# GNN layer pair on one core: the split edge attributes go through one table of 128-row pairs instead of two tables, and the splitting is moved behind the second weight matrix

## The chip, the core and the metric

The kernel runs on one core of a Trainium2 chip. The metric is the device time in microseconds (us) of the whole program. Engines are named as in the profile: PE (TensorE matmul), PEld (its weight loads), DVE (VectorE), ACT (ScalarE), POOL (GpSimd) and SP (SyncE, which computes nothing here and issues most DMAs).

## The reference, cut to what matters

Two graph layers on 1250 nodes of width 512 and 20000 edges, each edge with 64 attributes. The part that the change is about is the second layer's edge product:

```python
edge_feat = jnp.concatenate([x[src], x[dst], edge_attr], axis=-1)   # 512 + 512 + 64
h = mish(edge_feat @ W1 + b1)
messages = mish(h @ W2 + b2)
agg = jax.ops.segment_sum(messages, dst, num_segments=x.shape[0])
```

Before it stands the first layer: an aggregation (`h + sum of neighbours`), a product with W1 (512 to 1024), batch norm, a product with W2 (1024 to 512), batch norm.

## The kernel before

**Stages.** Edges are counted into a node-by-node matrix with one-hot products (stage 1, to about 95 us of the trace). PE then forms the aggregation as a product with these counts (z0), the first product of layer one (`product_t` with MM_1), the second (`product_t` with MM_2), the transposes of the normalised nodes (`ht`), and the two node tables P and Q (`pq`, the products of layer two's W1 with the source and the target half). After that runs the loop over 79 edge pairs (a pair is two tiles of 128 edges, so 256 edges): POOL gathers P and Q rows per edge by indirect DMA, PE transposes them and adds the product with the edge attributes (`z1`), ACT and DVE form mish, PE forms `z2` and the segment sums. The final update and layer norm close the program.

**Split operands.** Every product is made of float32 operands split in a rounded high part and the remainder (`_HI`, `_LO`), three products in place of one. The weights and the edge attributes are split on the way: a high part by a cast, a low part by a subtraction.

**Edge attributes.** They are split once, stored in DRAM, and read back in the edge loop. 80 pairs are stored (79 and one of padding). SP loads raw attributes into `AT_RAW` (`load_raw`), POOL makes `AT_HI` and `AT_LO` (`attr_parts`, a cast L716 and a subtraction L721 of 128x256, 40 of each, one for two pairs), and SP stores both (`store_parts`, L510) into two tables `attr_high` and `attr_low`. A "double pair" below is two pairs, the unit of one cast: two pairs lie on the 128 partitions, 64 attributes each. A load brings two double pairs (256 KB), a store one double pair's high or low part (128 KB). In the edge loop each pair is read with two DMAs (L559), the high part onto partitions 0 to 63 of `AT_R` and the low part onto 64 to 127, so that one product with `WE` takes both.

**What sets the order.** Each engine works in the order of its own code and waits on semaphores; there is no scheduler. SP's order: W01 (layer one's W1), raw attributes and the first 6 of 20 split steps (12 double pairs), W02 once z0 is done (`z0_part`), steps 6 to 13, then after the first product (`mm_done` MM_2) the rows of biases and layer two's W1 into `WA`, the other steps, the row of b2, and, after the second product (MM_PQ), W2 and the stores of table P. POOL's order: adds of h0 into x by DMA, split steps 0 to 5, the split of W02 (L736, L739), a memset (L741), split steps 6 to 19, then, after layer one's last batch norm (`bn_ready`), the eight low parts of layer two's W1 (L747), then the gathers. PE waits for the eight low parts of W02 (`w02_lo`) ahead of the second product and for the first four of L747 (`w1_lo`) ahead of `pq`. In between it issues products whose result nobody reads (`idle_products`, L890).

Of the kernel before, what the change touches and what calls it, by code (L numbers as in the profile page):

```python
# [26 lines left out]
P = 128  # L27
NODES, DIM, HID0, EDGE_DIM = 1250, 512, 1024, 64
# [65 lines left out]
FINAL = EDGE_PAIRS - 1  # L94
assert EDGE_TILES == 2 * FINAL + 1 and FINAL % 2 == 0
SLOTS = 4
ATTR_STEPS, ATTR_FIRST, ATTR_SECOND = PAIRS // 4, 6, 14
BLOCKS = 4

BW = -(-NODES // (2 * BLOCKS)) * 2  # L100
# [22 lines left out]
def gnn_kernel(nc, x, src_cols, dst_cols, dst_rows, edge_attr_t, eps, cols, rows, w01, w02,  # L123
               w1, w2, w3, w4, out):
    ctx = ExitStack()
    with ctx:
# [62 lines left out]
        XWORK_0, _ = sb("mish3_work_0", [P, 2, BW], at=iota_at)  # L189
        XWORK_1, _ = sb("mish3_work_1", [P, 2, BW], at=b2_at)  # L190
        XWORK = (XWORK_0[:, :, :], XWORK_1[:, :, :])
        AT_RAW, _ = sb("edge_attr", [P, 2, 2, PW])
        B2_ROW, _ = sb("b2_row", [P, 1, DIM], at=place[0] - 4 * 4 * PW)
        AT_HI, _ = sb("edge_attr_hi", [P, 2, PW], F32R)
        AT_LO, _ = sb("edge_attr_lo", [P, 2, PW], F32R)
        assert place[0] <= nc.sbuf_usable_end
# [168 lines left out]

        p_tab = nc.dram_tensor("p_table", [NP, DIM], F32)
        q_tab = nc.dram_tensor("q_table", [NP, DIM], F32)
        at_tabs = [nc.dram_tensor(f"attr_{n}", [PAIRS, EDGE_DIM, PW], F32) for n in ("high", "low")]
        r_tab = nc.dram_tensor("range_table", [GROUPS, R_WORDS], I32)

        def sem(name):
            return ctx.enter_context(nc.semaphore(name))
# [30 lines left out]
        z0_hi, z0_lo, h1_hi, h1_lo, ht_hi, ht_lo = (sem(n) for n in  # L403
            ("z0_hi_made", "z0_lo_made", "h1_hi_made", "h1_lo_made", "ht_hi_made", "ht_lo_made"))
        q_moved, p_stored, q_stored = sem("q_moved"), sem("p_stored"), sem("q_stored")
        attr_raw = [sem(f"attr_raw_in{j}") for j in range(2)]
        attr_stored = [[sem(f"attr_{n}_stored{j}") for j in range(2)] for n in ("high", "low")]
        attr_in = [sem(f"attr_in{j}") for j in range(SLOTS)]
        attr_hi, attr_lo = sem("attr_hi"), sem("attr_lo")

# [75 lines left out]
        def _(sp):  # L486
# [14 lines left out]
            def two_pairs(table, n, count):
                return table[bass.ds(2 * n, 2 * count), :, :].rearrange("(q o) p e -> (o p) q e", o=2)

            def load_raw(m, j):
                sp.dma_start(AT_RAW[:, j, :, :], two_pairs(edge_attr_t, 2 * m, 2)).then_inc(attr_raw[j], 16)

            def store_parts(n, j):
                for made, part, table, stored in ((attr_hi, AT_HI, at_tabs[0], attr_stored[0]), (attr_lo, AT_LO, at_tabs[1], attr_stored[1])):
                    sp.wait_ge(made, n + 1)
                    sp.dma_start(two_pairs(table, n, 1), part[:, j:j + 1, :].bitcast(F32)).then_inc(stored[j], 16)  # L510

            def split_step(m, j, more=True):

                for k in range(2):
                    store_parts(2 * m + k, k)
                if more:
                    load_raw(m + 2, j)

            def split_steps(first, end):

                with sp.Fori(first // 2, end // 2) as i:
                    for j in range(2):
                        split_step(2 * i + j, j)

            sp.wait_ge(counts_added, HALVES * GROUPS)
            for c in range(KD):
                sp.dma_start(WA0[:, c, :], w01[c * P:(c + 1) * P, :]).then_inc(w01_in, 16)
            for j in range(2):
                load_raw(j, j)
            split_steps(0, ATTR_FIRST)  # L530
            sp.wait_ge(z0_part, 2 * NT)
            for c in range(KD):
                sp.dma_start(WB[:, 2 * c:2 * c + 2, :], w02[2 * c * P:2 * (c + 1) * P, :].rearrange("(k p) n -> p k n", p=P)).then_inc(w02_in, 16)

            split_steps(ATTR_FIRST, ATTR_SECOND)
            sp.wait_ge(mm_done, MM_2)
            sp.dma_start(ROWS[:, :, :], rows.partition_broadcast(P)).then_inc(rows_in, 16)
            sp.dma_start(WA[:, :, :], w1[0:2 * DIM, :].rearrange("(k p) n -> p k n", p=P)).then_inc(w1_in, 16)
            split_steps(ATTR_SECOND, ATTR_STEPS - 2)
            for j in range(2):  # L540
                split_step(ATTR_STEPS - 2 + j, j, more=False)
            sp.dma_start(B2_ROW[:, :, :], rows[ROW_B2:ROW_B2 + 1, :].partition_broadcast(P)).then_inc(b2_in, 16)
            sp.wait_ge(mm_done, MM_PQ)
            sp.dma_start(W2_RAW, w2.rearrange("(k p) n -> p k n", p=P)).then_inc(split_in, 16)
# [5 lines left out]
                sp.dma_start(p_tab[nt * P:(nt + 1) * P, :], PST[:, nt, :]).then_inc(p_stored, 16)  # L550
            sp.dma_start(WA[:, 0:KD, :], w3[0:DIM, :].rearrange("(k p) n -> p k n", p=P)).then_inc(w3a_in, 16)
            sp.wait_ge(p_stored, TABLE_STORED)
            for stored in attr_stored:
                for j in range(2):
                    sp.wait_ge(stored[j], 16 * ATTR_STEPS)

            def attributes(s, j):
                for rows, table in ((slice(0, EDGE_DIM), at_tabs[0]), (slice(EDGE_DIM, P), at_tabs[1])):
                    sp.dma_start(AT_R[rows, j, :].bitcast(F32),  # L559
                                 table[bass.ds(s, 1), :, :].rearrange("o p e -> (o p) e")).then_inc(attr_in[j], 16)  # L560

            for s in range(SLOTS):
                attributes(s, s)
# [31 lines left out]
        def _(pool):  # L595
# [112 lines left out]
            def attr_parts(first, end):

                for m in range(first, end):  # L710
                    pool.wait_ge(attr_raw[m % 2], 16 * (m // 2 + 1))
                    for k in range(2):
                        if m > 0:
                            pool.wait_ge(attr_stored[0][k], 16 * m)
                            pool.wait_ge(attr_lo, 2 * m + k - 1)
                        nc.gpsimd.tensor_copy(AT_HI[:, k, :], AT_RAW[:, m % 2, k, :]).then_inc(attr_hi, 1)  # L716
                    for k in range(2):
                        pool.wait_ge(attr_hi, 2 * m + k + 1)
                        if m > 0:
                            pool.wait_ge(attr_stored[1][k], 16 * m)  # L720
                        nc.gpsimd.tensor_tensor(AT_LO[:, k, :], AT_RAW[:, m % 2, k, :], AT_HI[:, k, :].bitcast(F32),  # L721
                                                ALU.subtract).then_inc(attr_lo, 1)

            pool.wait_ge(counts_added, HALVES * GROUPS)
            pool.wait_ge(h0_hi, NT)
            for done, part in enumerate((H0_HI, H0_LO)):
                for nt in range(NT):
# [1 line left out]
                        pool.wait_ge(x_added, 16 * NT)  # L729
                        pool.wait_ge(h0_lo, NT)  # L730
                    nc.gpsimd.dma_start(X[:, nt, :], part[:, nt, :].bitcast(F32), accum_op=ALU.add).then_inc(x_added, 16)
            attr_parts(0, ATTR_FIRST)
            pool.wait_ge(x_added, 32 * NT)
            pool.wait_ge(w02_in, 16 * KD)
            for k in range(KH):
# [4 lines left out]

            nc.gpsimd.memset(T1[:, :, NW:NP], 0.0).then_inc(pool_const, 1)  # L741

            attr_parts(ATTR_FIRST, ATTR_STEPS)
            pool.wait_ge(bn_ready, KH + KD)
            for k in range(2 * KD):
                pool.wait_ge(w1_hi, k + 1)
# [101 lines left out]
        def _(pe):  # L848
# [336 lines left out]
            for b in range(BLOCKS):  # L1185
                for o in range(KD):
                    n = KD * b + o
                    if n == 2:
                        pe.wait_ge(q_moved, NT)
                    if n >= 4:  # L1190
                        pe.wait_ge(up_moved, n - 3)
                    u_terms(Z2[:, n % 4, 0:BW], W3A_HI, W3A_LO, HT_HI, HT_LO, o, b)
                    if n in Z1_BEHIND:
                        s = Z1_BEHIND.index(n)
                        z1(s, s, 64, 32)
            z2(0, 0, 0)
            for s in range(2, SLOTS):
                edge_step(s, s, 64, 32, None)
            with pe.Fori(1, EDGE_PAIRS // SLOTS) as i:
                for j in range(SLOTS):  # L1200
                    edge_step(SLOTS * i + j, j, 64 * (i + 1), 32 * (i + 1), 2 * i + (j - 4) // 2)
            for s in range(EDGE_PAIRS - EDGE_PAIRS % SLOTS, EDGE_PAIRS + 4):
                edge_step(s, s % SLOTS, 64 * (s // SLOTS) + 32 * tiles(s), 32 * (s // SLOTS + 1), (s - 4) // 2)


            idle_products(1, IDLE_AG)
# [1143 lines left out]
```

## Time and profile before

| | |
|---|---|
| median of 3 runs | 1104.29 us (1103.52 to 1104.88) |
| the profiled execution | 1104.29 us, its span 1102.5 us |
| PE busy | 1047.5 us, 95% of the span |
| DVE, ACT, POOL busy | 80%, 81%, 66% |
| software queue (POOL's DMAs) | 87.58 MB, 39.7% of the 16 DMA engines' span |
| hardware queue (SP's DMAs) | 49.32 MB, 13.9% |

The span is the profiled window; 1.8 us of the program's time lie outside it. Times in the rows are in us from the start of the span, and a share under "busy" counts an engine only while it computes: SP's DMA issues show in its own timeline (SPq), with the time that the issue took.

### The profile page before, as it was taken

The page shows a single profiled execution, that of the slowest core. Times are in us where ns is not written, and L with a number is a line of the kernel's source. Part 1 is how long each engine was busy: PE and PEld are TensorE (multiplying, and loading weights), DVE is VectorE, ACT ScalarE, POOL GpSimd, SP SyncE. Part 2 cuts the span into 40 slices and gives each one's busy share as a digit, 9 for nine tenths or more (in the row PEclk, how much of TensorE's full clock was granted, in tenths as well). Part 3 has the DMA queues.
Part 4 walks back from the last instruction along what each step waited for, and adds up shares of the span by engine and source line. Part 5 has one row for each costly group of instructions (what it writes and reads, how often), then busy time and mean ns, then how long its engine had stood idle before and what let it go on. Part 6 is the DMA issues. An engine that isn't in the chain of part 4 may idle for free. (4 is left out here: it accounts for less than half of the span.)

```text
span 1102.5 us, 18499 instructions
## 1 busy us (share of the span) xinstructions
PE 1047.5 (95%) x5603; PEld 866.0 (79%) x5604; DVE 878.4 (80%) x1504; ACT 896.3 (81%) x1119; POOL 723.2 (66%) x638
## 2 busy tenths in 40 slices
PE   3768999999999999999999999999999999999997
PEld 1226889998889888888888888888888888888796
DVE  7998536726425489889999999999998988989786
ACT  6985735624503799999999999999999999999584
POOL 6874438732155577777788788888877777760217
PEclk9969999999999999999999999999999999999999
DMA  2005962662266476666666766766666666661002
GB/s 105 8 1 132 181 223 68 202 237 59 77 229 115 96 175 154 149 147 139 141 140 136 136 141 144 141 134 139 142 137 140 143 137 138 140 127 39 1 1 94
DMA packets 79458, 137.43 MB, mean 125 GB/s; under 512 B 10731, under 2 KB 36588, under 8 KB 79286
## 3 DMA queue, kind: packets, MB, share of 16 engines
q0 software_dynamic: 38048, 87.58, 39.7%
q1 hardware_dynamic: 41366, 49.32, 13.9%
q8 instruction: 21, 0.34, 0.1%
q14 instruction: 23, 0.19, 0.1%
HBM read 113.33 MB, written 18.29 MB: 119 GB/s over the span
## 5 line engine op out<-in xcount | busy, mean ns | idle before, releaser
L766 POOL DMA_INDIRECT gather_pq<-q_table,dst x157 | 301.9, 1923 | 57.4 <-issue 47.5
L758 POOL DMA_INDIRECT gather_pq<-p_table,src x157 | 185.4, 1181 | 111.3 <-PE banks L1118 58.3
L1134 PE MATMUL banks<-w_lo,h_hi 128*128 128x512 f32 x620 | 244.2, 394 | 2.5 <-DVE banks L2137 2.1
L1135 PE MATMUL banks<-w_hi,h_hi 128*128 128x512 f32 x620 | 242.4, 391 | 0.0
L1139 PE MATMUL banks<-w_hi,h_lo 128*128 128x512 f32 x620 | 166.0, 390 | 0.0
L1134 PEld LDWEIGHTS banks<-w_lo,h_hi 128*128 128x128 f32 x620 | 116.3, 188 | 33.3 <-issue 6.4
L2108 DVE SCALAR_TENSOR_TENSOR h_full<-mish_work,banks 128x512 f32<-128x512 f32 (+1 forms) x154 | 98.4, 681 | 49.4 <-ACT mish_work L1444 47.5
L1139 PEld LDWEIGHTS banks<-w_hi,h_lo 128*128 128x128 f32 x620 | 116.4, 188 | 24.6
L1135 PEld LDWEIGHTS banks<-w_hi,h_hi 128*128 128x128 f32 x620 | 116.5, 188 | 21.5
L2133 DVE SCALAR_TENSOR_TENSOR message<-mish_work,banks 128x1024 f32<-128x1024 f32 x78 | 95.3, 1222 | 8.5 <-ACT mish_work L1468 0.6
L1111 PE MATMUL banks<-ident,gather_pq 128*128 128x128 f32 x628 | 97.7, 277 | 1.7 <-DMA gather_pq<-q_table,dst 0.5
L2147 DVE TENSOR_TENSOR message_lo<-message,message_hi 128x1024 fp32r<-128x1024 f32 x78 | 95.8, 1228 | 0.1
L1118 PE MATMUL banks<-edge_attr_parts,we_hi 128*128 128x256 f32 (+1 forms) x316 | 94.7, 322 | 0.0
L2122 DVE TENSOR_TENSOR h_lo<-h_full,h_hi 128x1024 fp32r<-128x1024 f32 (+1 forms) x77 | 93.1, 1210 | 0.0
L1111 PEld LDWEIGHTS banks<-ident,gather_pq 128*128 128x128 f32 x628 | 70.4, 140 | 26.6 <-DVE h_full L2108 21.8
L1468 ACT ACTIVATE mish_work<-mish_work 128x1024 f32<-128x1024 f32 (+1 forms) x79 | 83.5, 1057 | 2.5
L1436 ACT ACTIVATE mish_work<-mish_work 128x1024 f32<-128x1024 f32 (+1 forms) x77 | 81.4, 1057 | 2.4
L1440 ACT ACTIVATE mish_work<-mish_work 128x1024 f32<-128x1024 f32 (+1 forms) x77 | 81.3, 1056 | 2.4
L1464 ACT ACTIVATE mish_work<-mish_work 128x1024 f32<-128x1024 f32 (+1 forms) x79 | 83.0, 1050 | 0.1
L1460 ACT ACTIVATE mish_work<-mish_work 128x1024 f32<-128x1024 f32 (+1 forms) x79 | 82.4, 1043 | 0.1
L1118 PE MATMUL banks<-edge_attr_parts,we_lo 128*128 128x256 f32 (+1 forms) x316 | 81.7, 280 | 0.0
L1432 ACT ACTIVATE mish_work<-banks 128x1024 f32<-128x1024 f32 (+1 forms) x77 | 77.2, 1002 | 5.2 <-PE banks L1118 5.2
(272 smaller groups left out, 2674.9 us busy)
## 6 DMA issues: line engine op xcount, KB each, us to landing
edge_attr<-in_edge_attr_t SPq DMA_DIRECT2D x20, 256.0 KB, 2.9
attr_high<-edge_attr_hi SPq DMA_DIRECT2D x40, 128.0 KB, 2.1
attr_low<-edge_attr_lo SPq DMA_DIRECT2D x40, 128.0 KB, 1.8
edge_attr_parts<-attr_high SPq DMA_DIRECT2D x79, 64.0 KB, 2.6
edge_attr_parts<-attr_low SPq DMA_DIRECT2D x79, 64.0 KB, 3.3
x_nodes<-h_hi POOLq DMA_DIRECT2D x10, 256.0 KB, 14.9
x_nodes<-h_lo POOLq DMA_DIRECT2D x10, 256.0 KB, 7.9
p_table<-p_stage SPq DMA_DIRECT2D x10, 256.0 KB, 2.0
```

What stands on the lines that cost most here:

```text
L758: nc.gpsimd.indirect_dma_start(GP[:, 2 * j + k, :], None, p_tab[:, :], bass.IndirectOffsetOnAxis(ap=SRC[:, 2 * s + k:2 * s + k + 1], axis= ...
L766: nc.gpsimd.indirect_dma_start(GP[:, 2 * j + k, :], None, q_tab[:, :], bass.IndirectOffsetOnAxis(ap=DST[:, 2 * s + k:2 * s + k + 1], axis= ...
L1111: pe.matmul(Z1v[:, c, k * P:(k + 1) * P], GP[:, 2 * slot + k, c * P:(c + 1) * P], IDENT[:, :], is_transpose=True, skip_group_check=True, s ...
L1118: mm = pe.matmul(Z1v[:, c, 0:P * tiles(s)], w[:, c * P:(c + 1) * P], AT_R[:, slot, 0:P * tiles(s)], skip_group_check=True, start=False, st ...
L1134: pe.matmul(at, h_high(s, j)[:, c, e], W2_LO[:, c, :], start=False, stop=False, skip_group_check=True)
L1135: pe.matmul(at, h_high(s, j)[:, c, e], W2_HI[:, c, :], start=False, stop=False, skip_group_check=True)
L1139: mm = pe.matmul(at, h_low(s, j)[:, c, e], W2_HI[:, c, :], start=False, stop=(c == KD - 1), skip_group_check=True)
L1468: nc.scalar.activation(z2_work(s), z2_work(s), ACT.Exp, scale=-1.0).then_inc(b_r, 1)
L2108: nc.vector.scalar_tensor_tensor(h_full_of(s)[:, at[0], at[1]], z1_work(s)[:, at[0], at[1]], -0.5, Z1v[:, at[0], at[1]], ALU.add, ALU.mult ...
L2122: nc.vector.tensor_tensor(h_low(s, j)[:, :, 0:P * tiles(s)], h_full_of(s)[:, :, 0:P * tiles(s)], h_high(s, j)[:, :, 0:P * tiles(s)].bitcas ...
L2133: nc.vector.scalar_tensor_tensor(MSG[:, :, :], EB[:, :, :], -0.5, z2_out(s, j), ALU.add, ALU.mult).then_inc(msg_full, 1)
L2147: nc.vector.tensor_tensor(MSG_LO[:, :, :], MSG[:, :, :], MSG_HI[:, :, :].bitcast(F32), ALU.subtract).then_inc(msg_lo, 1)
```

## The change

The two tables become one, `attr_parts`, of [80, 128, 256]: rows 0 to 63 of a pair are its high part, rows 64 to 127 its low part. So the edge loop reads a pair with one DMA of 128 KB instead of two of 64 KB. A store can then not take a double pair at once: per double pair there are four stores of 64 partitions (high and low, for each of two pairs) instead of two of 128 partitions. `AT_RAW` holds one double pair per slot instead of two, and a load brings one (128 KB, 40 loads instead of 20). All split steps stand behind the load of W02 on SP and behind the split of W02 and the memset on POOL; the load of layer two's W1 stands behind 20 of the 40 double pairs, where it stood behind 28. POOL makes each low part right behind its high part.

```diff
-ATTR_STEPS, ATTR_FIRST, ATTR_SECOND = PAIRS // 4, 6, 14
+ATTR_BREAK = 20
...
-        AT_RAW, _ = sb("edge_attr", [P, 2, 2, PW])
+        AT_RAW, _ = sb("edge_attr", [P, 2, PW])
...
-            for j in range(2):
-                load_raw(j, j)
-            split_steps(0, ATTR_FIRST)
             sp.wait_ge(z0_part, 2 * NT)
             for c in range(KD):
                 sp.dma_start(WB[:, 2 * c:2 * c + 2, :], w02[2 * c * P:2 * (c + 1) * P, :].rearrange("(k p) n -> p k n", p=P)).then_inc(w02_in, 16)
 
-            split_steps(ATTR_FIRST, ATTR_SECOND)
+            def load_raw(n, j):
+                sp.dma_start(AT_RAW[:, j, :], edge_attr_t[bass.ds(2 * n, 2), :, :].rearrange("o p e -> (o p) e")).then_inc(attr_raw[j], 16)
+
+            def store_parts(n, j):
+                for done, part, rows in ((attr_hi, AT_HI, slice(0, EDGE_DIM)), (attr_lo, AT_LO, slice(EDGE_DIM, P))):
+                    sp.wait_ge(done, n + 1)
+                    for k in range(2):
+                        sp.dma_start(at_tab[bass.ds(2 * n + k, 1), rows, :].rearrange("o p e -> (o p) e"),
+                                     part[EDGE_DIM * k:EDGE_DIM * (k + 1), j, :].bitcast(F32)).then_inc(attr_stored[j], 16)
+
+            def split_pairs(first, end):
+
+                with sp.Fori(first // 2, end // 2) as i:
+                    for j in range(2):
+                        store_parts(2 * i + j, j)
+                        load_raw(2 * i + 2 + j, j)
+
+            for j in range(2):
+                load_raw(j, j)
+            split_pairs(0, ATTR_BREAK)
             sp.wait_ge(mm_done, MM_2)
             sp.dma_start(ROWS[:, :, :], rows.partition_broadcast(P)).then_inc(rows_in, 16)
             sp.dma_start(WA[:, :, :], w1[0:2 * DIM, :].rearrange("(k p) n -> p k n", p=P)).then_inc(w1_in, 16)
-            split_steps(ATTR_SECOND, ATTR_STEPS - 2)
+            split_pairs(ATTR_BREAK, PAIRS // 2 - 2)
...
             def attributes(s, j):
-                for rows, table in ((slice(0, EDGE_DIM), at_tabs[0]), (slice(EDGE_DIM, P), at_tabs[1])):
-                    sp.dma_start(AT_R[rows, j, :].bitcast(F32),
-                                 table[bass.ds(s, 1), :, :].rearrange("o p e -> (o p) e")).then_inc(attr_in[j], 16)
+                sp.dma_start(AT_R[:, j, :].bitcast(F32), at_tab[bass.ds(s, 1), :, :].rearrange("o p e -> (o p) e")).then_inc(attr_in[j], 16)
...
-            attr_parts(0, ATTR_FIRST)
             pool.wait_ge(x_added, 32 * NT)
             pool.wait_ge(w02_in, 16 * KD)
...
-            attr_parts(ATTR_FIRST, ATTR_STEPS)
+            def attr_parts(n):
+
+                j = n % 2
+                pool.wait_ge(attr_raw[j], 16 * (n // 2 + 1))
+                if n >= 2:
+                    pool.wait_ge(attr_stored[j], 64 * (n // 2))
+                nc.gpsimd.tensor_copy(AT_HI[:, j, :], AT_RAW[:, j, :]).then_inc(attr_hi, 1)
+                pool.wait_ge(attr_hi, n + 1)
+                nc.gpsimd.tensor_tensor(AT_LO[:, j, :], AT_RAW[:, j, :], AT_HI[:, j, :].bitcast(F32), ALU.subtract).then_inc(attr_lo, 1)
+
+            for n in range(PAIRS // 2):
+                attr_parts(n)
```

SP's queue, at the split loop. Before: two raw loads, and the first half of a loop body, whose stores take 128 partitions (`edge_attr` is `AT_RAW`; an ISA row sets an address register; the brackets name the semaphore that is waited for).

```order
L505 DMA edge_attr<-in_edge_attr_t 128x2x256 x2
L521 UNCONDITIONAL_BRANCH
L521 ISA
L510 ISA [waits attr_hi]
L510 DMA attr_high<-edge_attr_hi 128x256
L510 DMA attr_low<-edge_attr_lo 128x256 [waits attr_lo]
L509 REGISTER_ALU
L510 ISA [waits attr_hi]
L510 DMA attr_high<-edge_attr_hi 128x256
L510 DMA attr_low<-edge_attr_lo 128x256 [waits attr_lo]
L505 ISA
L505 DMA edge_attr<-in_edge_attr_t 128x2x256
```

The changed kernel's SP in the same loop, the first half of its body (one double pair, where the rows above are two):

```order
L520 UNCONDITIONAL_BRANCH
L520 ISA
L515 ISA [waits attr_hi]
L515 DMA attr_parts<-edge_attr_hi 64x256
L515 ISA
L515 DMA attr_parts<-edge_attr_hi 64x256
L515 ISA [waits attr_lo]
L515 DMA attr_parts<-edge_attr_lo 64x256
L515 ISA
L515 DMA attr_parts<-edge_attr_lo 64x256
L509 ISA
L509 DMA edge_attr<-in_edge_attr_t 128x256
```

Per double pair SP had an address row and two stores, and every second time a load; now it has four address rows with four stores and, each time, an address row with a load.

POOL, around the split of W02 (`w_hi<-weights_b`, `w_lo<-weights_b,w_hi`). Before, 12 double pairs are made ahead of it and 28 behind it:

```order
L721 TENSOR_TENSOR edge_attr_lo<-edge_attr,edge_attr_hi 128x256 [waits attr_low_stored1,attr_hi]
L736 CAST w_hi<-weights_b 128x512 [waits w02_in,x_added]
L736 CAST w_hi<-weights_b 128x512 x7
L739 TENSOR_TENSOR w_lo<-weights_b,w_hi 128x512 [waits w02_hi_made] x8
L741 MEMSET act_t 128x4x24
L716 CAST edge_attr_hi<-edge_attr 128x256 [waits attr_lo,attr_high_stored0,attr_raw_in0]
L716 CAST edge_attr_hi<-edge_attr 128x256 [waits attr_lo,attr_high_stored1]
L721 TENSOR_TENSOR edge_attr_lo<-edge_attr,edge_attr_hi 128x256 [waits attr_low_stored0,attr_hi]
```

In the changed kernel:

```order
L704 DMA x_nodes<-h_lo 128x512 [waits h0_lo,x_added] x10
L708 CAST w_hi<-weights_b 128x512 [waits w02_in,x_added]
L708 CAST w_hi<-weights_b 128x512 x7
L711 TENSOR_TENSOR w_lo<-weights_b,w_hi 128x512 [waits w02_hi_made] x8
L713 MEMSET act_t 128x4x24
L721 CAST edge_attr_hi<-edge_attr 128x256 [waits attr_raw0]
L723 TENSOR_TENSOR edge_attr_lo<-edge_attr,edge_attr_hi 128x256 [waits attr_hi]
L721 CAST edge_attr_hi<-edge_attr 128x256 [waits attr_raw1]
L723 TENSOR_TENSOR edge_attr_lo<-edge_attr,edge_attr_hi 128x256 [waits attr_hi]
L721 CAST edge_attr_hi<-edge_attr 128x256 [waits attr_stored0,attr_raw0]
```

The 12 double pairs that stood ahead of W02 stand behind it, with the other 28, and casts and subtractions alternate. PE, DVE and ACT keep their instructions and their order.

## Rows read from the trace of the kernel before

**Rows 1.** Windows: us, busy us of PE, PEld, DVE, ACT, POOL; PEclk, DMA share, GB/s.

```profile
264.00:275.00 11.00, 9.60 (x49) 7.01 (x48) 7.74 (x33) 9.12 (x18) 5.16 (x5) 1.00 0.42 121
275.00:306.00 31.00, 31.00 (x154) 25.60 (x153) 13.75 (x23) 16.54 (x30) 5.83 (x4) 1.00 0.20 77
...
366.00:1000.00 634.00, 630.44 (x3296) 520.32 (x3295) 577.45 (x813) 622.07 (x668) 489.38 (x325) 1.00 0.66 138
```

**Rows 2.** Timeline of PE: start, us, engine, line, operation, [idle before <-releaser].

```profile
147.28 0.40 PE L953 MATMUL banks<-counts_hi,h_lo 128*128 128x512 f32 x1
149.35 0.38 PE L1035 MATMUL banks<-z_t_lo,w_hi 128*128 128x314 f32 x1 [1.67 <-DVE z_t_lo L1973]
...
204.86 0.30 PE L1035 MATMUL banks<-hidden_lo,w_hi 128*128 128x314 f32 x1
...
274.43 0.39 PE L1078 MATMUL banks<-w_hi,h_t_lo 128*128 128x512 f32 x1
```

**Rows 3.** Timeline of POOL: split of W02, last split step, low parts of W1.

```profile
166.53 4.53 POOL L736 CAST w_hi<-weights_b 128x512 fp32r<-128x512 f32 x8 [11.20 <-DMA weights_b<-in_w]
171.01 11.26 POOL L739 TENSOR_TENSOR w_lo<-weights_b,w_hi 128x512 fp32r<-128x512 f32 x8
182.21 0.17 POOL L741 MEMSET act_t<- 128x96 f32 x1
...
244.81 1.44 POOL L721 TENSOR_TENSOR edge_attr_lo<-edge_attr,edge_attr_hi 128x256 fp32r<-128x256 f32 x2
266.94 4.98 POOL L747 TENSOR_TENSOR w_lo<-weights_a,w_hi 128x512 fp32r<-128x512 f32 x4 [20.70 <-DVE bn_shift L1630]
```

**Rows 4.** Timeline of SP: W02, and one period of the split loop.

```profile
156.52 1.95 SPq L533 DMA_DIRECT2D weights_b<-in_w  x4
...
193.31 0.41 SPq L505 DMA_DIRECT2D edge_attr<-in_edge_attr_t  x1
194.11 0.33 SPq L510 DMA_DIRECT2D attr_high<-edge_attr_hi  x1
195.10 0.33 SPq L510 DMA_DIRECT2D attr_low<-edge_attr_lo  x1
195.69 0.33 SPq L510 DMA_DIRECT2D attr_high<-edge_attr_hi  x1
196.12 0.41 SPq L510 DMA_DIRECT2D attr_low<-edge_attr_lo  x1
196.74 0.41 SPq L505 DMA_DIRECT2D edge_attr<-in_edge_attr_t  x1
197.77 0.33 SPq L510 DMA_DIRECT2D attr_high<-edge_attr_hi  x1
```

**Rows 5.** Lines L510 and L546 of SP: duration of an issue, ns, min/median/max.

```profile
L510 SPq DMA_DIRECT2D attr_high<-edge_attr_hi x40: 327/333/1300, 129.3 to 246.0; - x40
...
L546 SPq DMA_DIRECT2D agg_nodes<-in_w x2: 561/576/591, 264.7 to 265.3; - x2
```

**Rows 6.** Line L559, the two reads of a pair, as rows 5.

```profile
L559 SPq DMA_DIRECT2D edge_attr_parts<-attr_high x79: 465/469/600, 308.5 to 979.6; - x79
```

**Rows 7.** DMA issues: KB each, median us from issue to landing.

```profile
edge_attr<-in_edge_attr_t SPq DMA_DIRECT2D x20, 256.0 KB, 2.9
attr_high<-edge_attr_hi SPq DMA_DIRECT2D x40, 128.0 KB, 2.1
...
weights_a<-in_w SPq DMA_DIRECT2D x1, 2048.0 KB, 12.9
```

**Rows 8.** Timeline of POOL: two slow subtractions, and the longest wait.

```profile
210.48 3.87 POOL L721 TENSOR_TENSOR edge_attr_lo<-edge_attr,edge_attr_hi 128x256 fp32r<-128x256 f32 x2
...
229.25 0.40 POOL L716 CAST edge_attr_hi<-edge_attr 128x256 fp32r<-128x256 f32 x1 [10.35 <-DMA attr_high<-edge_attr_hi]
```

**Rows 9.** Timeline of PE: products of 128x512 at the lower clock and the higher.

```profile
82.51 1.32 PE L890 MATMUL banks<-b_parts,ones 128*128 128x512 f32 x2
...
86.06 0.77 PE L890 MATMUL banks<-b_parts,ones 128*128 128x512 f32 x2
```

More of the change, by code:

```diff
@@ L191, in gnn_kernel @@
         XWORK = (XWORK_0[:, :, :], XWORK_1[:, :, :])
-        AT_RAW, _ = sb("edge_attr", [P, 2, 2, PW])
-        B2_ROW, _ = sb("b2_row", [P, 1, DIM], at=place[0] - 4 * 4 * PW)
+        AT_RAW, _ = sb("edge_attr", [P, 2, PW])
+        B2_ROW, _ = sb("b2_row", [P, 1, DIM], at=place[0] - 4 * 2 * PW)
         AT_HI, _ = sb("edge_attr_hi", [P, 2, PW], F32R)
@@ L367, in gnn_kernel @@
         q_tab = nc.dram_tensor("q_table", [NP, DIM], F32)
-        at_tabs = [nc.dram_tensor(f"attr_{n}", [PAIRS, EDGE_DIM, PW], F32) for n in ("high", "low")]
+        at_tab = nc.dram_tensor("attr_parts", [PAIRS, P, PW], F32)
         r_tab = nc.dram_tensor("range_table", [GROUPS, R_WORDS], I32)
@@ L405, in gnn_kernel @@
         q_moved, p_stored, q_stored = sem("q_moved"), sem("p_stored"), sem("q_stored")
-        attr_raw = [sem(f"attr_raw_in{j}") for j in range(2)]
-        attr_stored = [[sem(f"attr_{n}_stored{j}") for j in range(2)] for n in ("high", "low")]
+        attr_raw = [sem(f"attr_raw{j}") for j in range(2)]
+        attr_stored = [sem(f"attr_stored{j}") for j in range(2)]
         attr_in = [sem(f"attr_in{j}") for j in range(SLOTS)]
@@ L499, in _ @@
             sp.dma_start(RANGE[0:1, :], r_tab.rearrange("(o s) j -> o (s j)", o=1)).then_inc(range_in, 16)
[L501 to L521, printed above, removed]
-                    for j in range(2):
-                        split_step(2 * i + j, j)
             sp.wait_ge(counts_added, HALVES * GROUPS)
@@ L527, in _ @@
                 sp.dma_start(WA0[:, c, :], w01[c * P:(c + 1) * P, :]).then_inc(w01_in, 16)
-            for j in range(2):
-                load_raw(j, j)
-            split_steps(0, ATTR_FIRST)
             sp.wait_ge(z0_part, 2 * NT)
@@ L538, in _ @@
             sp.dma_start(WA[:, :, :], w1[0:2 * DIM, :].rearrange("(k p) n -> p k n", p=P)).then_inc(w1_in, 16)
-            split_steps(ATTR_SECOND, ATTR_STEPS - 2)
+            split_pairs(ATTR_BREAK, PAIRS // 2 - 2)
             for j in range(2):
-                split_step(ATTR_STEPS - 2 + j, j, more=False)
+                store_parts(PAIRS // 2 - 2 + j, j)
             sp.dma_start(B2_ROW[:, :, :], rows[ROW_B2:ROW_B2 + 1, :].partition_broadcast(P)).then_inc(b2_in, 16)
@@ L552, in _ @@
             sp.wait_ge(p_stored, TABLE_STORED)
-            for stored in attr_stored:
-                for j in range(2):
-                    sp.wait_ge(stored[j], 16 * ATTR_STEPS)
+            for j in range(2):
+                sp.wait_ge(attr_stored[j], 16 * PAIRS)
             def attributes(s, j):
-                for rows, table in ((slice(0, EDGE_DIM), at_tabs[0]), (slice(EDGE_DIM, P), at_tabs[1])):
-                    sp.dma_start(AT_R[rows, j, :].bitcast(F32),
-                                 table[bass.ds(s, 1), :, :].rearrange("o p e -> (o p) e")).then_inc(attr_in[j], 16)
+                sp.dma_start(AT_R[:, j, :].bitcast(F32), at_tab[bass.ds(s, 1), :, :].rearrange("o p e -> (o p) e")).then_inc(attr_in[j], 16)
             for s in range(SLOTS):
@@ L705, in _ @@
                     tables_ready()
[L708 to L722, printed above, removed]
             pool.wait_ge(counts_added, HALVES * GROUPS)
@@ L1194, in _ @@
                         s = Z1_BEHIND.index(n)
-                        z1(s, s, 64, 32)
+                        z1(s, s, 64, 16)
             z2(0, 0, 0)
             for s in range(2, SLOTS):
-                edge_step(s, s, 64, 32, None)
+                edge_step(s, s, 64, 16, None)
             with pe.Fori(1, EDGE_PAIRS // SLOTS) as i:
                 for j in range(SLOTS):
-                    edge_step(SLOTS * i + j, j, 64 * (i + 1), 32 * (i + 1), 2 * i + (j - 4) // 2)
+                    edge_step(SLOTS * i + j, j, 64 * (i + 1), 16 * (i + 1), 2 * i + (j - 4) // 2)
             for s in range(EDGE_PAIRS - EDGE_PAIRS % SLOTS, EDGE_PAIRS + 4):
-                edge_step(s, s % SLOTS, 64 * (s // SLOTS) + 32 * tiles(s), 32 * (s // SLOTS + 1), (s - 4) // 2)
+                edge_step(s, s % SLOTS, 64 * (s // SLOTS) + 32 * tiles(s), 16 * (s // SLOTS + 1), (s - 4) // 2)
             idle_products(1, IDLE_AG)
```

## The prediction

> **What bounds the kernel now.** I read the windows by stage first [rows 1]. PE is busy for 31.00 of 31.00 us from 275 to 306 and for 630.44 of 634 in the edge loop, so whatever PE loses early comes back nowhere: a wait put ahead of `pq` is paid in full. Then PE's timeline [rows 2], for the three times that the moved work must meet: z0 ends at 147.28 + 0.40 = 147.7, the second product starts at 204.86 (it needs all of W02's low parts), and the first P product starts at 274.43 (it needs four low parts of layer two's W1). Then POOL's timeline [rows 3]: the low parts of W02 end at 171.01 + 11.26 = 182.3, 22.6 us before they are needed; the split of the attributes ends at 244.81 + 1.44 = 246.3, and POOL then sits idle for 20.70 until `bn_ready`, at 266.94. Those 20.7 us are all the slack that the attribute split has. From 266.94 four low parts take 4.98, to 271.9, and PE begins at 274.43, so 2.5 us more come on top. SP's timeline [rows 4] shows what sets the split's pace: stores and loads, not POOL's 0.40 for a cast [rows 8] and 1.44 / 2 = 0.72 for a subtraction [rows 3].
>
> **Where the moved work starts.** SP issues W02 at 156.52, behind its sixth split step, and POOL starts on it at 166.53, 10.0 later [rows 3, 4]. With the steps gone SP issues it when z0 ends, 147.7, and POOL starts at 157.7. The split and the memset take 182.21 + 0.17 - 166.53 = 15.8, so the first attribute cast starts at 173.5 instead of 182.4. That is 8.9 us gained, for 12 more double pairs behind it. The second product has W02 9 us earlier than before and gains nothing, it did not wait.
>
> **The pace of a double pair.** Before, one period of two double pairs is the distance of two raw loads, 196.74 - 193.31 = 3.43 [rows 4], so 1.72 for one. In it SP issues four stores and a load. The gaps between issues are: 196.12 - 196.02 = 0.10 where no address row stands between; 195.69 - 195.43 = 0.26 with one and a wait; 196.74 - 196.53 = 0.21 ahead of a load; 194.11 - 193.72 = 0.39 behind a load; 197.77 - 197.15 = 0.62 behind a load at the loop's end. The last two may hold some waiting.
>
> After, two double pairs take eight stores and two loads, each with an address row of its own. In a double pair the gaps are 0.21 + 0.26 + 0.21 between the stores and 0.21 ahead of the load, 0.89, twice 1.78; behind the loads 0.39 + 0.62 = 1.01; the loads' issues 2 x 0.41 = 0.82. Together 3.61, and eight times the issue of a store of 64 partitions, which the trace does not show. The nearest rows: a store of 128 partitions, 0.333 [rows 5], the same direction; a load of 64 partitions, 0.469 [rows 6], the same shape; and a larger load of 64 partitions, 0.576 [rows 5]. I take 0.40, between the first two, and keep 0.333 and 0.576 as ends. So 3.61 + 3.20 = 6.81 for two, **3.41 us for one double pair**; the ends are 3.14 and 4.11. If the last two gaps hold 0.5 of waiting, the lower end is 2.9.
>
> The other limit is the chain of one buffer: raw load to landing 2.9 [rows 7], cast 0.40, 0.43 until SP's first store (a guess, from gaps of this size), four stores 1.60, gaps 0.68, 0.21 to the next load: 6.2 for two. A store lands in 2.1 [rows 7], sooner than the load behind it. So SP limits, closely followed by latency; with cheap issues the chain keeps the pace at about 3.0. POOL, at 1.12 for a double pair, does not.
>
> The Trainium skill, "DMA: Bandwidth & Descriptors", Rules for kernel authors, says that two transfers to disjoint partition halves gain nothing and one of 128 partitions should be used. For the reads in the edge loop that speaks for this change, for the stores against it. The rows agree as far as issues go: 0.469 and 0.576 for 64 partitions, 0.333 for 128. By a rule that half a store costs half an issue the sum would be the second rival below.
>
> **The sum.** SP takes up the first double pair 0.8 after 173.5 and issues the raw load of the last one 38 paces on; that lands in 2.9, and cast and subtraction follow, so POOL ends at 173.5 + 38 x 3.41 + 4.4 = 307.5. To that comes the load of the rows and of W1. Before, the stores behind it kept POOL waiting for 10.35 [rows 8], about 9.5 more than its usual wait. Now SP issues it after 20 double pairs, at about 242, and 12.9 later [rows 7] it is in; POOL's next cast would have started at about 250 and starts at about 256. I take 6, bounds 0 and 9.5. W1 is in at 255, ahead of 264.7, where the first issue that waits for the second product stands [rows 5], so ACT's casts of it don't wait. POOL's ops are also slowed where DVE works on SBUF operands, 3.87 for two subtractions instead of 1.44 [rows 8]; most of that lies under SP's pace, I take 1, bounds 0 and 4. So POOL ends at 314.5, four low parts of W1 take 4.98, PE starts `pq` at 319.5 instead of 274.4: **45 us**. `bn_ready` has long been set, and PE has by then done its transposes and idle products.
>
> PE then comes back from a wait of 45 us. In this trace it works at the lower of its two clocks (1.2 GHz) at 82.51, two products of 512 columns in 1.32, and at the higher (2.4 GHz) 3.5 us later, 0.77 [rows 9]. A restart may cost a few us at half speed: 2, bounds 0 and 10.
>
> SP's later work (b2 row, W2, stores of P) moves with the loop's end. W2 is needed by DVE behind the third node tile, about as late as it now comes: 0, up to 2. `w1_lo` 4 to 7, the gathers and the tables keep their distance from `pq`. What the edge loop can win by one read of a pair instead of two is bounded by PE's idle there, 634 - 630.44 = 3.6; I take 0. The attribute work gone from 129.3 [rows 5] to 156.5 [rows 4] can at most shorten the 1.67 that PE waits for DVE at 149.35 [rows 2]: 0.
>
> Sum: 45 + 2 = +47 on the profiled execution's own 1104.29 (span 1102.5 and 1.8 outside it), which is also the median of the three runs: **1151 us**.
>
> **Rivals.**
> *1. No slower.* The new loop keeps the old pace of 1.72: POOL ends at 173.5 + 40 x 1.72 + 9.5 = 252, before 266.94, and the program stays at 1104, or 1102.6 if the 1.67 at 149.35 goes too. The point from which it decides is 38 x pace + 4.4 + 7 = 266.94 - 173.5, a pace of 2.16. For it: POOL's own work is 1.12, and DMA bandwidth is far from used up. Against: even ten issues at 0.333 and 0.41 without any gap take 3.5 for two.
> *2. Half a store, half an issue.* At 0.167 the issues and gaps are 4.94 for two, 2.47 each, if landings overlap better than I count: POOL ends at 173.5 + 93.9 + 4.4 + 7 = 278.8, PE starts at 283.8, +9: 1114. Between it and my forecast lies the chain of one buffer at 3.0: 298.9, 303.9, +29.5: 1134.
> *3. Dear stores.* At 0.576, 4.11: 173.5 + 156.2 + 4.4 + 7 = 341.1, 346.1, +72, and a slow restart of 2 to 10: 1178 to 1186. For it: both sorts of 64-partition issues in the trace are dearer than any store. Against: they are loads.
> *4. The wait moves somewhere else.* W1's load lands so late that ACT's casts decide. At the forecast's pace it has 9 us in hand, and POOL's chain ends 50 us later; it adds nothing.
>
> **How the numbers follow.** Forecast, paces of 2.9 to 3.8, 1128 to 1168: 0.65. Rival 2 at its price and up to 1128: 0.12. Rival 3, over 1168: 0.16. Rival 1: 0.05. Rival 4 or an unforeseen loss: 0.02. The range runs from 1122 to 1182: it leaves out rival 1, half of rival 2 and the end of rival 3. Within 0.2% (about what can be told from no change here) lies rival 1's first case, 0.03; faster its second, 0.02; slower 0.95.
>
> **What would show it.** The profile of the changed kernel should have POOL's first cast of W02 at 158 and its first attribute cast at 173 to 174; SP's new line with 160 stores of about 0.40, loads 6.8 apart two by two; POOL mostly idle for DMA in the split; its last subtraction near 314; and PE with one wait of about 45 us for `w_lo` of POOL ahead of L1078's successor, where there was none. From there all times should be shifted alike, and the edge loop as long as before within 3.6 us. The prediction is wrong if the last subtraction comes before 267, if the pace is outside 2.9 to 4.1, or if PE's wait shows and the end does not move with it.

## The result and the profile after

The changed kernel takes 1155.28 us (median of 4 runs, 1153.55 to 1155.75), the kernel before on the same chip 1104.01 (4 runs). The ratio is 1.046, 95% interval [1.0443, 1.0479]: 51.3 us slower, where 47 were forecast (1151, range 1122 to 1182). The profiled execution took 1156.01, its span is 1154.1, 51.6 more than the span before.

The place is the one that was forecast. These are the windows of the changed kernel (us, busy us of PE, PEld, DVE, ACT, POOL, then the granted clock, DMA share, GB/s), cut where PE begins z0 and where it begins the P products; the windows of the kernel before, cut at the same instructions, stand under them.

```profile
0.00:97.86 97.86, 51.37 (x184) 20.42 (x186) 85.45 (x274) 72.24 (x136) 70.55 (x128) 0.83 0.09 32
97.86:323.97 226.11, 174.78 (x1122) 163.83 (x1123) 95.95 (x236) 98.46 (x154) 88.65 (x122) 0.90 0.50 128
323.97:1154.10 830.13, 816.37 (x4297) 681.25 (x4297) 695.14 (x995) 725.72 (x830) 570.06 (x390) 1.00 0.58 127
```

```profile
0.00:96.59 96.59, 58.33 (x184) 21.82 (x186) 85.52 (x274) 72.14 (x136) 68.66 (x128) 0.88 0.10 33
96.59:274.43 177.84, 174.69 (x1122) 164.04 (x1123) 97.13 (x228) 96.24 (x150) 89.91 (x121) 1.00 0.60 171
274.43:1102.50 828.07, 814.44 (x4298) 680.10 (x4296) 695.78 (x1005) 727.89 (x835) 564.63 (x390) 1.00 0.58 125
```

The middle stretch is 48.27 us longer with the same PE work in it (174.78 against 174.69): that is a wait. The last one is 2.06 longer. The first one, 1.27 longer, has the same instructions in both kernels; more on it at the end. Together 51.6.

PE's waits in the changed kernel from 90 to 420 us (releaser, us in total, times, longest) name the wait, the first of them new:

```profile
PE banks L1062 <- POOL w_lo L731: 48.8, 1, 48.8
PE banks L1019 <- DVE z_t_lo L1957: 1.7, 1, 1.7
```

POOL's timeline, the counterpart of [rows 3]:

```profile
157.50 4.53 POOL L708 CAST w_hi<-weights_b 128x512 fp32r<-128x512 f32 x8 [29.34 <-DMA weights_b<-in_w]
161.99 10.06 POOL L711 TENSOR_TENSOR w_lo<-weights_b,w_hi 128x512 fp32r<-128x512 f32 x8
172.00 0.18 POOL L713 MEMSET act_t<- 128x96 f32 x1
172.12 0.40 POOL L721 CAST edge_attr_hi<-edge_attr 128x256 fp32r<-128x256 f32 x1
...
258.69 0.40 POOL L721 CAST edge_attr_hi<-edge_attr 128x256 fp32r<-128x256 f32 x1 [11.70 <-DMA edge_attr<-in_edge_attr_t]
...
318.31 0.72 POOL L723 TENSOR_TENSOR edge_attr_lo<-edge_attr,edge_attr_hi 128x256 fp32r<-128x256 f32 x1
319.00 7.38 POOL L731 TENSOR_TENSOR w_lo<-weights_a,w_hi 128x512 fp32r<-128x512 f32 x6
```

POOL starts the attributes at 172.1 instead of 182.4, ends them at 319.0 instead of 246.3, and has no idle time left ahead of W1's low parts, where it had 20.70. SP's timeline shows what it was waiting for, the counterpart of [rows 4] (one period of two double pairs, two stores in a row):

```profile
186.23 0.42 SPq L509 DMA_DIRECT2D edge_attr<-in_edge_attr_t  x1
187.19 1.15 SPq L515 DMA_DIRECT2D attr_parts<-edge_attr_hi  x2
188.53 1.14 SPq L515 DMA_DIRECT2D attr_parts<-edge_attr_lo  x2
189.87 0.42 SPq L509 DMA_DIRECT2D edge_attr<-in_edge_attr_t  x1
190.49 1.15 SPq L515 DMA_DIRECT2D attr_parts<-edge_attr_hi  x2
191.83 1.14 SPq L515 DMA_DIRECT2D attr_parts<-edge_attr_lo  x2
193.17 0.42 SPq L509 DMA_DIRECT2D edge_attr<-in_edge_attr_t  x1
```

SP goes from one issue to the next with 0.2 between them and 0.54 at the loop's end, where it takes up the next round. A period takes 193.17 - 186.23 = 6.94, 3.47 for a double pair. The price of an issue that no row of before showed, from line L515 and from the edge loop's single read, L549 (ns, min/median/max):

```profile
L515 SPq DMA_DIRECT2D attr_parts<-edge_attr_hi x80: 473/481/1198, 172.7 to 319.4; - x80
L515 SPq DMA_DIRECT2D attr_parts<-edge_attr_lo x80: 473/473/606, 174.2 to 320.7; - x80
L549 SPq DMA_DIRECT2D edge_attr_parts<-attr_parts x79: 328/333/433, 360.2 to 1031.2; - x79
```

A store of 64 partitions costs what a load of 64 partitions costs [rows 6], 0.47, and a load of 128 partitions, 0.33, what a store of 128 costs [rows 5].

### The profile page after: what moved, and what is told of

Its sections match the earlier page's. It is cut to its first block and busy times, and to the rows that moved or that the text cites. A ratio compares the mean times of both kernels' runs of the same rounds, so it can differ in the third digit from the quotient of the medians.

```text
span 1154.1 us, 18647 instructions
## 1 busy us (share of the span) xinstructions
PE 1042.5 (90%) x5603; PEld 865.5 (75%) x5604; DVE 876.5 (76%) x1504; ACT 896.4 (78%) x1119; POOL 729.3 (63%) x638
## 5 line engine op out<-in xcount | busy, mean ns | idle before, releaser
L742 POOL DMA_INDIRECT gather_pq<-p_table,src x157 | 188.8, 1203 | 105.8 <-PE banks L1102 52.4
```

What stands on the lines that cost most here:

```text
L742: nc.gpsimd.indirect_dma_start(GP[:, 2 * j + k, :], None, p_tab[:, :], bass.IndirectOffsetOnAxis(ap=SRC[:, 2 * s + k:2 * s + k + 1], axis= ...
```

## The experiments

Three theories stood against each other. A: SP's issues set the pace of the split, and the change costs what this puts beyond POOL's slack. B: the 12 double pairs that were moved behind W02 are the cost. C: the raw slots of one double pair are, since each cast then waits for a load to land.

**The order alone.** The kernel before, all split steps behind W02.

```diff
             sp.wait_ge(z0_part, 2 * NT)
...
+            for j in range(2):
+                load_raw(j, j)
-            split_steps(ATTR_FIRST, ATTR_SECOND)
+            split_steps(0, ATTR_SECOND)
...
-            attr_parts(0, ATTR_FIRST)
             pool.wait_ge(x_added, 32 * NT)
...
-            attr_parts(ATTR_FIRST, ATTR_STEPS)
+            attr_parts(0, ATTR_STEPS)
```

> The kernel before with one part of the change: all 20 split steps (40 double pairs) behind W02 on SP and POOL; two tables, stores of 128 partitions and loads of 256 KB as before. Theory A (SP's issues set the pace, and the change costs what passes POOL's 20.7 us of slack): POOL starts the attributes at about 172, keeps about 1.9 us per double pair (before: 63.9 us for 28 with the 9.5 of W1's load in it), ends at 172 + 40 x 1.94 + 9.5 = 259, before 267: 1104, no change within 2 us. Theory B (putting 12 double pairs behind W02 is what costs): most of the 51 us, over 1125. Theory C (one double pair per raw slot, so the landing of the loads sets the pace): 1104, its part is not in here.

Measured: 1105.81 against 1105.78 for the kernel before on that chip, ratio 1.000 [0.9989, 1.001]. POOL's timeline at the end of the split:

```profile
257.01 1.45 POOL L720 TENSOR_TENSOR edge_attr_lo<-edge_attr,edge_attr_hi 128x256 fp32r<-128x256 f32 x2
269.15 4.99 POOL L745 TENSOR_TENSOR w_lo<-weights_a,w_hi 128x512 fp32r<-128x512 f32 x4 [10.70 <-DVE bn_shift L1628]
```

It ends at 258.5 (259 were expected) and still waits 10.70. The move takes half of the slack and no time. Theory B in its plain form is out.

**The table alone.** The kernel before, with one table, four stores of 64 partitions per double pair and one read per pair.

```diff
+                    for k in range(2):
+                        sp.dma_start(at_tab[bass.ds(2 * n + k, 1), rows, :].rearrange("o p e -> (o p) e"),
+                                     part[EDGE_DIM * k:EDGE_DIM * (k + 1), j, :].bitcast(F32)).then_inc(stored[j], 16)
-                    sp.dma_start(two_pairs(table, n, 1), part[:, j:j + 1, :].bitcast(F32)).then_inc(stored[j], 16)
```

> The kernel before with the other part alone: one table, four stores of 64 partitions per double pair and one read per pair; order and loads of 256 KB as before. Theory A: a step of two double pairs takes 8 stores of 0.475, a load of 0.41 and about 1.7 of gaps, 5.9, so 2.96 each; W02 goes out at about 169, its low parts are ready at 195, ahead of 205; POOL ends at 195 + 28 x 2.96 + 9.4 = 287, PE starts the P products at 292 instead of 274.4, and a slow restart of up to 2: 1122 to 1125. Theory B (order) and theory C (raw slots): 1104 to 1108, neither part is in here.

Measured: 1128.28, ratio 1.0199 [1.0181, 1.0217], 22.5 us over the kernel before on that chip. PE's wait is there, 19.8, in its waits, and one period in SP's timeline is 6.16:

```profile
PE banks L1078 <- POOL w_lo L747: 19.8, 1, 19.8
```

```profile
230.42 0.41 SPq L505 DMA_DIRECT2D edge_attr<-in_edge_attr_t  x1
...
236.58 0.41 SPq L505 DMA_DIRECT2D edge_attr<-in_edge_attr_t  x1
243.00 0.41 SPq L505 DMA_DIRECT2D edge_attr<-in_edge_attr_t  x1
```

The next is 6.42, so 3.14 for a double pair where 2.96 were expected (the gaps at each issue were counted too small), which is 5 us over the 28; the time is 3 us above the range that theory A gave. B and C expected nothing here.

**The order and the table.** The whole change, but with raw loads of two double pairs as before.

> The kernel before with the one table (four stores of 64 partitions) and all steps behind W02, W1's load behind 20 double pairs, but the raw loads of two double pairs as before: the whole change less its raw slots. Theory A: two double pairs take SP the 6.29 that they took with the table alone, so 40 take 126; POOL starts at 172, loses 6 to 9 to W1's load and ends at 304 to 307; PE starts the P products at 309 to 312: 35 to 37 later than before, with the slow restart 37 to 40 on the kernel before, 1142 to 1146. Rival (the moved steps cost nothing, as they did with the cheap stores): 1128, as with the table alone. Rival (the raw slots cost nothing): 1155, as the whole change.

Measured: 1141.08 against 1105.11, ratio 1.0333 [1.0317, 1.0348], 36.0 us. PE waits 32.3. So the move that was free with the cheap stores costs 13.5 us with the dear ones: 12 double pairs at 3.14 are 38 us, of which POOL's earlier start on the attributes (170.8 instead of 196.9 with the table alone) pays 26. Neither rival holds.

The whole change takes 14 us more than this run; it differs in the raw slots and in POOL's alternation of casts and subtractions. A raw load of one double pair instead of two means one more load for SP in every two double pairs: 0.42 and a gap of 0.2. Two double pairs take the changed kernel 6.94, and 6.29 with the larger loads, the mean of the two periods above; over 19 of them that is 12 of the 14 us. The forecast had these loads in its sum.

**Wide stores in the changed kernel.** Two tables, two stores of 128 partitions, two reads; order and raw slots of the change stay.

```diff
-                    for k in range(2):
-                        sp.dma_start(at_tab[bass.ds(2 * n + k, 1), rows, :].rearrange("o p e -> (o p) e"),
-                                     part[EDGE_DIM * k:EDGE_DIM * (k + 1), j, :].bitcast(F32)).then_inc(attr_stored[j], 16)
+                    sp.dma_start(table[bass.ds(2 * n, 2), :, :].rearrange("o p e -> (o p) e"),
+                                 part[:, j, :].bitcast(F32)).then_inc(attr_stored[j], 16)
```

> The changed kernel with two tables, two stores of 128 partitions per double pair and two reads per pair; its order and its raw slots of one double pair stay. Theory A: SP needs about 1.85 per double pair, the chain of one buffer (load lands in 2.1, cast and subtraction 1.2, two issues and their gaps 0.8) 4.1 for two, so the pace is about 2.1; POOL ends at 172 + 38 x 2.1 + 3.5 + 9.4 + 2 = 267, just at bn_ready: 1104 to 1108. Theory C: the pace stays near 3.3 and the time near 1150. Theory B: 1155, the order is unchanged.

Measured: 1104.96 against 1105.78, ratio 0.9993 [0.9982, 1.0003]: the whole loss is gone with the order and the slots of the change in place. POOL ends 1.20 ahead of `bn_ready`:

```profile
264.31 0.74 POOL L724 TENSOR_TENSOR edge_attr_lo<-edge_attr,edge_attr_hi 128x256 fp32r<-128x256 f32 x1
266.25 4.99 POOL L732 TENSOR_TENSOR w_lo<-weights_a,w_hi 128x512 fp32r<-128x512 f32 x4 [1.20 <-DVE bn_shift L1615]
```

That refutes C as the cause, and the run lies close to the point of balance: at this pace the order and the slots of the change cost nothing. The pace is 2.33 in the first half ((215.75 - 171.52) / 19) and about 2.0 in the second, where SP's loads at 256.23 and 260.18 are two double pairs apart:

```profile
256.23 0.35 SPq L509 DMA_DIRECT2D edge_attr<-in_edge_attr_t  x1
...
260.18 0.35 SPq L509 DMA_DIRECT2D edge_attr<-in_edge_attr_t  x1
```

**Four raw slots in the changed kernel.**

```diff
-        AT_RAW, _ = sb("edge_attr", [P, 2, PW])
+        AT_RAW, _ = sb("edge_attr", [P, 4, PW])
...
-                with sp.Fori(first // 2, end // 2) as i:
...
-                        load_raw(2 * i + 2 + j, j)
...
+                with sp.Fori(first // 4, end // 4) as i:
...
+                        load_raw(4 * i + 4 + j, j)
```

> The changed kernel with four raw slots of one double pair instead of two, all else as it is. Theory A: SP is the limit, the pace stays 3.47, 1152 to 1156. Theory C: the landing is hidden, the pace falls towards 2.5, 1155 - 38 x 1.0 = 1117 or so. Theory B: 1155.

Measured: 1152.34, ratio 1.0412 [1.0388, 1.0436]. The change itself stands at 1.0447 to 1.046, so 3 to 5 us are won, where theory C expected 38. SP's loads in the second half are 13.69 apart over four double pairs here (292.94 - 279.25), and 14.28 in the changed kernel (twice 7.14):

```profile
279.25 0.42 SPq L509 DMA_DIRECT2D edge_attr<-in_edge_attr_t  x1
...
292.94 0.42 SPq L509 DMA_DIRECT2D edge_attr<-in_edge_attr_t  x1
293.90 1.15 SPq L515 DMA_DIRECT2D attr_parts<-edge_attr_hi  x2
```

That is 0.15 per double pair, and it can't be put down to the landing of the raw load, for the edit changes two more things. SP's loop takes four double pairs in a round, so the gap at its end (293.90 - 293.36 = 0.54, where it is 0.2 to 0.26 elsewhere) comes half as often: about half of the 0.15. And the last four double pairs, instead of the last two, go out without loads between their stores, with the casts 2.56 apart at the end (311.22 and 313.78). The profile shows no wait of SP for POOL in the second half of either kernel. What the landing costs here is not shown to be anything.

**A fifth store.** The changed kernel with one more store of 64 partitions per double pair, into a table that nobody reads.

```diff
+                sp.dma_start(spare_tab[bass.ds(2 * n, 1), :, :].rearrange("o p e -> (o p) e"),
+                             AT_HI[0:EDGE_DIM, j, :].bitcast(F32)).then_inc(attr_stored[j], 16)
```

> The changed kernel with a fifth store of 64 partitions per double pair, into a table that nobody reads. Theory A (SP issues without a pause): 0.475 + 0.19 = 0.665 more per double pair, 38 x 0.665 = 25 us later: 1180. Rival (SP waits for landings or for POOL in each period, and an issue fits into the wait): 0 to 13 us, under 1168.

Measured: 1180.71, ratio 1.0674 [1.0654, 1.0693], against 1155.24 for the changed kernel on the same chip: 25.5 us for 40 issues, 0.64 each. POOL ends at 345.64 + 0.72 = 346.4, 27 later (this execution took 1183.35):

```profile
345.64 0.72 POOL L726 TENSOR_TENSOR edge_attr_lo<-edge_attr,edge_attr_hi 128x256 fp32r<-128x256 f32 x1
346.32 4.92 POOL L734 TENSOR_TENSOR w_lo<-weights_a,w_hi 128x512 fp32r<-128x512 f32 x4
```

An added issue lengthens the program by its full duration and gap, since nothing in SP's period is idle.

**The changed kernel again**, for the comparisons on that chip.

> The changed kernel once more, beside the three below on the same chip: 1155 within 1.5 us, in every theory.

Measured: 1155.24, ratio 1.0447 [1.0432, 1.0461].

**Two reads per pair in the edge loop of the changed kernel.**

```diff
+                for rows in (slice(0, EDGE_DIM), slice(EDGE_DIM, P)):
+                    sp.dma_start(AT_R[rows, j, :].bitcast(F32),
+                                 at_tab[bass.ds(s, 1), rows, :].rearrange("o p e -> (o p) e")).then_inc(attr_in[j], 16)
```

> The changed kernel, each pair read from the one table by two reads of 64 partitions as before, instead of one of 128. Theory A: the edge loop is bound by PE, the single read gains nothing: equal to the changed kernel within 1 us. Rival (the merged read wins back part of the loss in the edge loop): 2 to 4 us slower than the changed kernel.

Measured: 1154.47, ratio 1.0447 [1.043, 1.0463], the same as the changed kernel. The single read, the purpose that the one table serves, is worth nothing that can be measured here: PE sets the edge loop.

**Idle products in the wait.** 193 and then 214 more products whose result nobody reads, ahead of PE's wait.

```diff
-IDLE_HT, IDLE_PQ = 4, 7
+IDLE_HT, IDLE_PQ = 4, 200
```

> The changed kernel with 193 more idle products of 512 columns ahead of PE's wait for the low parts of W1, some 45 us of them, so that PE is busy nearly until POOL is done. If the slow restart costs 2.1 us (ten products at 0.43 instead of 0.23): 1153, 2 us faster than the changed kernel, the wait itself unchanged in its end. Rival (the restart costs nothing by itself): equal to the changed kernel.

> The changed kernel with 214 more idle products than it has (21 more than the run before), so that they end at about 322.5 and PE waits for the low parts of W1 for a fraction of a us or not at all. If the lower clock after the wait costs 2 us: the P products start at the higher clock (0.39 each, not 0.63) and the kernel is 2 us faster than the changed kernel, 1153 to 1153.5. Rival (the restart is not what the 2 us are, or PE slows for another reason): equal to the changed kernel, 1155.

Measured: 1154.45, ratio 1.0446 [1.0432, 1.046], with 193; with 214, on another occasion, 1153.91 against 1105.11, ratio 1.0453 [1.0433, 1.0472]. Neither is told apart from the changed kernel; a gain of 2 us is neither seen nor excluded by these intervals. The first left PE a wait of 5.6 and it restarted at the lower clock as before (granted clock 0.50 from 323.47 to 327.03). PE's timeline of the second:

```profile
273.56 50.38 PE L874 MATMUL banks<-b_parts,ones 128*128 128x512 f32 x221
326.92 0.50 PE L1062 MATMUL banks<-w_hi,h_t_lo 128*128 128x512 f32 x1 [2.98 <-POOL w_lo L731]
...
328.18 0.61 PE L1062 MATMUL banks<-w_hi,h_t_hi 128*128 128x512 f32 x1
...
331.73 0.47 PE L1062 MATMUL banks<-w_hi,h_t_lo 128*128 128x512 f32 x1
```

Here a wait of 2.98 was left. The first products ran at the higher clock (2.4 GHz, granted clock 1.00 up to 328.18), and then the lower one (1.2 GHz, granted 0.52) came all the same, from 328.2 to 331.7. It was delayed, not avoided: the first 12 products and four transposes take 4.81 (326.92 to 331.73) where they take 3.08 in the kernel before, 1.7 more, and 5.21 in the changed kernel, 2.1 more. In the first run it is 4.83. So both runs left most of the restart in place and could win little. What a restart without any wait would give was not tried; that these 2 us belong to the lower clock rests on the rows of the next section, not on an experiment.

## Why the prediction came out

**Where the time is lost.** The prediction put it in one wait of PE ahead of the P products, for POOL's low parts of W1, and in nothing after it. PE waits 48.8 there; the stretch after it is 2.06 longer. The edge loop keeps its length.

**Start.** 173.5 was forecast, 172.1 came, although z0 ended 1.3 later in this execution: W02 took 157.50 - 148.99 = 8.5 from issue to the first cast instead of 10.0, and its low parts 10.06 instead of 11.26 [rows 3].

**The pace.** The forecast was SP's issues and gaps, 3.41 per double pair. In steady stretches it is 3.47. Two errors in it nearly cancel: the store of 64 partitions was taken as 0.40 and costs 0.47 to 0.48 (+0.6 in a period), and the gaps were taken too long (2.79 where 6.94 - 3.80 - 0.84 = 2.30 are left), of which the prediction had said that two may hold some waiting. That the sum came so close is luck in these two terms. Over both halves the loads are 3.58 and 3.57 apart: (243.57 - 175.52) / 19 and (315.68 - 262.12) / 15. Of the 2.1 us that the first half is longer than 19 steady paces, 0.5 is the one wait of SP for POOL that the profile shows:

```profile
SPq L515 <- POOL edge_attr_lo L723: 0.5, 1, 0.5
```

It is for a subtraction that took 1.84 instead of 0.74, at 211.85, while DVE was busy without a pause (7.00 of 7.00 us from 210 to 217). Another 1.3 are two issues that took 1.20 and 1.06 instead of 0.47, at 204.38 and 223.11. In the second half a period takes 7.14, with gaps of 0.33 ahead of a load and 0.63 at the loop's end. The profile names no wait of SP there, and why these gaps are longer stays open.

The other limit, the chain of one buffer, was put at 6.2 for a period, "closely" behind SP. It is not that close. The raw loads, half the size of those before, land in 2.1 (median) instead of 2.9, and SP comes to the stores long after the cast is done:

```profile
262.12 0.34 SPq L509 DMA_DIRECT2D edge_attr<-in_edge_attr_t  x1
...
266.43 1.15 SPq L515 DMA_DIRECT2D attr_parts<-edge_attr_hi  x2
...
269.26 0.34 SPq L509 DMA_DIRECT2D edge_attr<-in_edge_attr_t  x1
```

```profile
264.18 0.40 POOL L721 CAST edge_attr_hi<-edge_attr 128x256 fp32r<-128x256 f32 x1 [3.10 <-DMA edge_attr<-in_edge_attr_t]
```

The cast ends at 264.58 and its stores begin at 266.43: 1.85 us of a period of 7.14 are not used by the chain. That leaves 5.3 for it, 2.65 for a double pair, and less with cheaper issues, so the 3.0 at which the prediction put it beside its second rival was too much. With wide stores, which take two issues out of the chain, it does set the pace: SP waits for POOL 16 times from 232 to 262, 4.1 us together, at about 2.0 for a double pair.

With 38 paces of 3.58 instead of 3.41 the term comes out 6 us too small, 1 of which the prediction had as a term of its own.

**W1's load.** 6 was the forecast. SP's own schedule shows 18.55 between its loads at 243.57 and 262.12, in which three paces would be 10.7: 8 lost. The timeline of SP there:

```profile
243.57 0.42 SPq L509 DMA_DIRECT2D edge_attr<-in_edge_attr_t  x1
244.20 0.34 SPq L529 DMA_DIRECT2D rows<-in_rows  x1
244.59 0.43 SPq L530 DMA_DIRECT2D weights_a<-in_w  x1
...
252.37 0.79 SPq L509 DMA_DIRECT2D edge_attr<-in_edge_attr_t  x1
259.28 1.15 SPq L515 DMA_DIRECT2D attr_parts<-edge_attr_hi  x2
```

The raw load issued at 249.09 lands behind the 13.0 of W1, and SP has nothing to store from 253.2 to 259.3. The term was mis-sized by 2.

**The sum.** Start -1.4, pace +5, W1 +2, and the ends, ahead of SP's first load and behind its last, -1: +4.6, so POOL ends at 319.0 instead of 314.5, and PE starts at 323.97 instead of 319.5. These terms are where the forecast is 4 us low; they lay inside its bounds.

**The restart.** +2 was taken, with bounds 0 and 10. PE's first products after the wait take 0.63, at the lower clock (granted clock 0.51 from 323.97 to 328.36), and from 328.36 on 0.40 (granted 1.00):

```profile
323.97 0.80 PE L1062 MATMUL banks<-w_hi,h_t_lo 128*128 128x512 f32 x1 [48.77 <-POOL w_lo L731]
324.57 0.63 PE L1062 MATMUL banks<-w_lo,h_t_hi 128*128 128x512 f32 x1
...
327.98 0.55 PE L1062 MATMUL banks<-w_hi,h_t_lo 128*128 128x512 f32 x1
328.36 0.40 PE L1062 MATMUL banks<-w_lo,h_t_hi 128*128 128x512 f32 x1
```

The ten products up to 328.36 take 4.39, where in the kernel before ten took about 2.3 at their distance of 0.23. That is 2.1, as much as the last stretch is longer. In the second profiled execution of the changed kernel, counted over 12 products and four transposes, it is 2.8 (5.92 against 3.08).

**The rivals.** "No slower" was priced with the point from which it decides, a pace of 2.16. The run with wide stores has a mean pace of 2.16 over both halves, 44.23 + 29.27 us for 34 double pairs, and ends 1.2 us ahead of `bn_ready`. So the point is about right, though two errors cancel in it: the attributes started at 169.7 instead of 173.5, and W1's load cost 10 instead of 6 (SP's loads at 215.75 and 232.47 are 16.7 apart, three paces are 6.5). "Half a store, half an issue" is refuted by L515: the half store costs 0.47 against 0.33. The Trainium skill's rule ("DMA: Bandwidth & Descriptors", Rules for kernel authors) to move 128 partitions with one transfer is borne out on the issuing side: four stores of 64 partitions take 1.90 of SP's time, two of 128 take 0.67. "Dear stores" did not come, the small load of 64 partitions was the right neighbour and not the one of 0.576. The wait did not move somewhere else either: it is for POOL's `w_lo`.

## What to carry to other kernels

When work is moved or cut into more transfers, count it on the queue that issues it: so many issues by issue time plus gap, and set that pace against the idle time that the last waiting engine has in the profile. Half the partitions is not half the price; here it is more than the full one (0.47 against 0.33). And a saving on the side that is hidden (here the reads of the edge loop) is worth nothing, while the price may fall on a side that can't hide it: here 20 us of slack, and a split of the attributes that takes 147 us instead of 64.

## What the runs showed that was not expected

The issue time on SP is the same for a store and a read of the table and differs with the shape: 0.333 for 128x256 in both, 0.47 for 64x256 in both. In the rows of before, where every store had 128 partitions and both reads had 64, the shape and the direction could not be told apart. The shape is not all of it: the raw loads of 128x256 took 0.34 to 0.42.

Filling a wait with idle products right up to its last 3 us did not keep the clock: the lower level came 1.3 us after the restart and lasted 3.5 us, and why it came then is not shown.

The first stage has the same code in all these kernels, and it ended at 97.86 in the profiled execution of the changed kernel, at 96.59 in that of the kernel before; its granted clock was 0.83 and 0.88. This 1.3 us of the 51.6 is a difference between executions and is not put down to the change.
